# Attention on one core: score products of two heads alternate between the row halves of TensorE's array, with the softmax still head by head

## The chip, the cores and the metric

The kernel runs on one core of one Trainium2 chip. The time is the device time of one execution in microseconds (us). The core's engines are TensorE (matrix products into PSUM, eight banks of 512 float32 columns on 128 partitions), VectorE, ScalarE, GpSimd and the queues that issue DMAs. Each runs its own list in program order; semaphores order them against one another. GpSimd doesn't touch PSUM in this kernel.

## The reference, cut to what matters

Four graph layers work on x (384 nodes, 1024 features), each on the normalised input, and each is added to x. The change lies in the first, an attention over all pairs of nodes with 16 heads of 64 features:

```python
h = jnp.maximum(_layernorm(x, axis=-1), 0.0)
q = h @ wq.T + bq;  q2 = (q @ wiq.T + biq).reshape(N, H, D).transpose(1, 0, 2)
# k2 and v2 likewise
scores = jnp.einsum('hnd,hmd->hnm', q2, k2) * scale + mask[None]
attn = jax.nn.softmax(scores, axis=-1)
out = jnp.einsum('hnm,hmd->hnd', attn, v2)
out = out.transpose(1, 0, 2).reshape(N, OUT_F)
x = x + out @ wo.T + bo
```

The other three layers (a graph convolution, a mean aggregation with two weight pairs, a sparse weight) follow it and are as before.

## The kernel before, in words

Every float32 operand of a product is split in a high and a low part, and a product is three: high x high, low x high, high x low (`mm3`, L1158 to L1160), all into one PSUM bank. `q2` and `k2` (in the buffers `c_act` and `d_act`) hold two heads per block of 128 partitions: the even head in partitions 0 to 63, the odd one in 64 to 127. A score product therefore uses 64 of the array's 128 rows.

The attention has these steps for head h, with t and j over the three tiles of 128 nodes:

- `scores(h)`, TensorE: three tiles into banks 0 to 2, three products each of 64 x 384. Tile t waits until the mask step has read tile t of head h-1 (`sc_read`).
- `mask_scores(h)`, VectorE L910: adds the mask, writes to one of three buffers (`prob`), and takes the row's extremum.
- `exps(h)`, ScalarE L624: exponential in place, with the row sum.
- `row_sums(h)`, VectorE L915: reciprocal of the sums.
- the scaling by it, GpSimd L476: three tiles.
- `turn_probs(h)`, TensorE L1263: nine transposes of 128 x 128 into banks 3 to 5.
- `probs_hi(h)`, ScalarE L630, and `probs_lo(h)`, VectorE L920: high and low part of the turned tiles.
- `attend(h)`, TensorE: nine products of 128 x 384 into bank 6 or 7, by turns (the "values" below).
- `heads_hi(h)`, ScalarE L636, and `heads_lo(h)`, VectorE L927: the head's 64 rows with their bias, split into `q2`, which is the input of the output projection.

The order of each engine's list is written out by hand. In TensorE's loop an iteration is scores(h+3), turn_probs(h+1), attend(h). The scores of heads 0, 1 and 2 are computed ahead of it, in the three places between the last V products (L == 5, i == PAIRS - 1). Behind the loop stands the output projection (L == 6), whose first tile waits for the last head's low part before its 22nd product; its weights are flipped, split and used in a ring of four slots.

## Time and profile before

| what | value |
|---|---|
| time, median of 3 runs | 633.37 us (632.35 to 634.84) |
| the profiled execution: its time, its span | 633.36 us, 631.4 us |
| TensorE busy | 605.7 us, 96% of the span |
| share of TensorE in the chain that ended last | 88% |
| the attention loop, first turn to the output projection | 242.27 to 308.79 us of the span |
| granted TensorE clock, mean | 0.989 |

The times are from the span's start. In a view in order of time, a product's duration reaches past the start of the next one, as products are pipelined; what a product costs in a stream is the distance from its start to the next start. An instruction that stands merged (x9) shows the start of the first. "64\*128 64x384" is a product whose stationary operand has 64 rows and 128 columns and whose moving operand has 64 rows and 384 columns.

### The profile page before, as it was taken

The page shows a single profiled execution, that of the slowest core. Times are in us where ns is not written, and L with a number is a line of the kernel's source. Part 1 is how long each engine was busy: PE and PEld are TensorE (multiplying, and loading weights), DVE is VectorE, ACT ScalarE, POOL GpSimd, SP SyncE. Part 2 cuts the span into 40 slices and gives each one's busy share as a digit, 9 for nine tenths or more (in the row PEclk, how much of TensorE's full clock was granted, in tenths as well). Part 3 has the DMA queues.
Part 4 walks back from the last instruction along what each step waited for, and adds up shares of the span by engine and source line. Part 5 has one row for each costly group of instructions (what it writes and reads, how often), then busy time and mean ns, then how long its engine had stood idle before and what let it go on. Part 6 is the DMA issues. An engine that isn't in the chain of part 4 may idle for free.

```text
span 631.4 us, 9475 instructions
## 1 busy us (share of the span) xinstructions
PE 605.7 (96%) x3522; PEld 567.6 (90%) x3522; DVE 411.1 (65%) x791; ACT 271.4 (43%) x465; POOL 197.4 (31%) x203
## 2 busy tenths in 40 slices
PE   3899999999999999999999999999989999999996
PEld 3799999999998998888999999988869999988885
DVE  6899996767777657787886764423587333535354
ACT  5332235333344446787525455522354333524201
POOL 4148888864299944334101000000020000000013
PEclk9799999999999989999999999999989999999999
DMA  9996566699974592000174455344251443353002
GB/s 236 393 196 122 104 126 118 128 212 242 237 161 132 93 160 36 1 1 1 29 172 101 78 157 157 123 153 132 86 99 34 134 134 127 110 197 109 25 16 86
DMA packets 107931, 78.23 MB, mean 124 GB/s; under 512 B 46329, under 2 KB 101476, under 8 KB 107504
## 3 DMA queue, kind: packets, MB, share of 16 engines
q1 hardware_dynamic: 95872, 62.21, 36.6%
q0 software_dynamic: 11808, 15.42, 13.6%
q8 instruction: 26, 0.43, 0.3%
q14 instruction: 17, 0.14, 0.1%
q10 hardware_dynamic: 208, 0.03, 0.0%
HBM read 70.68 MB, written 6.96 MB: 123 GB/s over the span
## 4 chain that ended last, share of the span: by engine, by line
PE 88%; DVE 7%; ACT 2%; DMA 1%; issue 1%; SPq 0%; DVEq 0%; ACTq 0%
PE ps L1158 27%; PE ps L1159 27%; PE ps L1160 27%; PE ps L1263 3%; PE ps L1352 1%; DVE stats L783 1%; DMA x_sb<-in_x_dram 1%; PE ps L1195 1%; PE ps L1422 1%; DVE x_sb L1072 1%; DVE b_lo L1063 1%; DVE ring_lo L779 1%; PE ps L1367 0%; ACT ring_hi L510 0%; DVE b_lo L816 0%
## 5 line engine op out<-in xcount | busy, mean ns | idle before, releaser
L1158 PE MATMUL ps<-a_hi,ring_hi 128*128 128x384 f32 (+1 forms) x352 | 120.3, 342 | 0.5 <-ACT idx L580 0.5
L1159 PE MATMUL ps<-a_hi,ring_lo 128*128 128x384 f32 (+1 forms) x352 | 119.2, 339 | 0.0
L1160 PE MATMUL ps<-a_lo,ring_hi 128*128 128x384 f32 (+1 forms) x352 | 118.9, 338 | 0.0
L777 DVE TENSOR_TENSOR ring_lo<-raw,ring_hi 128x1024 fp32r<-128x1024 f32 (+2 forms) x56 | 67.2, 1218 | 54.6 <-ACT ring_hi L505 54.4
L428 POOL DMA_INDIRECT cells<-rows,place x48 | 74.9, 1561 | 33.7 <-DVE rows L885 19.3
L505 ACT ACTIVATE ring_hi<-raw 128x1024 fp32r<-128x1024 f32 (+2 forms) x56 | 57.5, 1047 | 58.5 <-PE ps L1160 58.5
L779 DVE TENSOR_TENSOR ring_lo<-ps,ring_hi 128x1024 fp32r<-128x1024 f32 x56 | 67.3, 1204 | 6.1 <-ACT ring_hi L510 5.9
L770 DVE STREAM_TRANSPOSE ps<-raw 128x1024 f32<-128x1024 f32 x56 | 70.0, 1251 | 0.3
L1158 PEld LDWEIGHTS ps<-a_hi,ring_hi 128*128 128x128 f32 (+1 forms) x352 | 67.1, 191 | 0.9 <-ACT idx L580 0.6
L1159 PEld LDWEIGHTS ps<-a_hi,ring_lo 128*128 128x128 f32 (+1 forms) x352 | 67.2, 191 | 0.1
L1160 PEld LDWEIGHTS ps<-a_lo,ring_hi 128*128 128x128 f32 (+1 forms) x352 | 67.1, 191 | 0.1
L1159 PE MATMUL ps<-ring_hi,d_act 128*128 128x512 f32 (+1 forms) x168 | 65.4, 389 | 0.0
L1158 PE MATMUL ps<-b_hi,ring_hi 128*128 128x384 f32 x192 | 64.7, 337 | 0.0
L510 ACT ACTIVATE ring_hi<-ps 128x1024 fp32r<-128x1024 f32 x56 | 56.9, 1021 | 17.1 <-PE ps L1160 9.2
L1160 PE MATMUL ps<-b_lo,ring_hi 128*128 128x384 f32 x192 | 64.2, 334 | 0.0
L1159 PE MATMUL ps<-b_hi,ring_lo 128*128 128x384 f32 x192 | 64.1, 334 | 0.0
L1158 PE MATMUL ps<-ring_hi,c_act 128*128 128x256 f32 (+2 forms) x168 | 55.3, 329 | 0.0
L1160 PE MATMUL ps<-ring_lo,c_act 128*128 128x256 f32 (+2 forms) x168 | 55.2, 328 | 0.0
L493 POOL TENSOR_TENSOR x_sb<-x_sb,mask 128x384 f32<-128x384 f32 (+1 forms) x6 | 7.6, 1284 | 150.2 <-ACT tmp L750 146.2
L611 ACT ACTIVATE b_hi<-ps,bias 128x384 fp32r<-128x384 f32 (+1 forms) x24 | 14.0, 582 | 61.4 <-PE ps L1160 61.4
L693 ACT ACTIVATE tmp<-ps,bias 128x384 f32<-128x384 f32 (+1 forms) x20 | 11.6, 581 | 61.3 <-PE ps L1160 61.3
L1158 PE MATMUL ps<-ring_hi,d_act 128*128 128x512 f32 x96 | 37.6, 391 | 0.0
(216 smaller groups left out, 1293.5 us busy)
## 6 DMA issues: line engine op xcount, KB each, us to landing
raw<-in_L_gnn_W_dram SPq DMA_DIRECT2D x22, 512.0 KB, 3.8
raw<-in_L_gnn_W_self_dram SPq DMA_DIRECT2D x16, 512.0 KB, 4.6
raw<-in_L_gnn_W_neigh_dram SPq DMA_DIRECT2D x16, 512.0 KB, 4.5
cells<-d_act POOLq DMA_DIRECT2D x3, 1729.5 KB, 10.3
raw<-in_L_gnn_wq_dram SPq DMA_DIRECT2D x32, 128.0 KB, 6.1
raw<-in_L_gnn_wiq_dram SPq DMA_DIRECT2D x32, 128.0 KB, 5.5
raw<-in_L_gnn_wk_dram SPq DMA_DIRECT2D x32, 128.0 KB, 2.6
raw<-in_L_gnn_wik_dram SPq DMA_DIRECT2D x32, 128.0 KB, 2.9
```

The costliest lines, as they stand in the source:

```text
L428: eng.indirect_dma_start(cells[c][:, :], bass.IndirectOffsetOnAxis(place[:, g:g + 1], 0), rows[:, g, :], None, bounds_check=N * N + P - 1, ...
L505: eng.activation(d, r, ACT.Copy).then_inc(w_hi, 1)
L510: eng.activation(ring_hi[:, s, :], flipped(s), ACT.Copy).then_inc(w_hi, 1)
L611: eng.activation(LAYER_OUT[L][0][:, bass.ds(o, 1), :], src_, ACT.Identity, bias=bias[:, row]).then_inc(acc_hi, 1)
L693: eng.activation(t, ps[0:rows, 4 + n % 2, 0:N], ACT.Relu, bias=bias[0:rows, b:b + 1]).then_inc(m_r, 1)
L770: eng.transpose(to, raw[:, s, :].rearrange("p (b k r) -> p k b r", b=QUADS, r=QW)).then_inc(turned_up, 1)
L777: eng.tensor_tensor(d, r, as32(h), ALU.subtract).then_inc(w_lo, 1)
L779: eng.tensor_tensor(ring_lo[:, s, :], flipped(s), as32(ring_hi[:, s, :]), ALU.subtract).then_inc(w_lo, 1)
L1158: eng.matmul(out_, l[0], r[0], start=first, stop=False)
L1159: eng.matmul(out_, l[1], r[0], start=False, stop=False)
L1160: return eng.matmul(out_, l[0], r[1], start=False, stop=last)
L1263: tr = eng.transpose(ps[:, 3 + j, t * P:(t + 1) * P], prob(h, t, slice(j * P, (j + 1) * P)), ident[:, :])
```

## The change

Scores are now computed in blocks: `score_block(g, t)` holds the six products of tile t of heads 2g and 2g+1, in the order high x high of both, low x high of both, high x low of both, so that neighbours in the list use different halves of the array's rows. A block writes two banks; four banks (0 to 3) hold two blocks. The turns move to banks 4 to 6, and the values have one bank, 7. There are four probability buffers instead of three (the fourth is `cells_own`, free by then), and the scores of four heads instead of three are computed ahead of the loop.

The loop goes by pairs. TensorE: turns(2g), block 0 of pair g+2, values(2g-1), turns(2g+1), block 1, values(2g), block 2. Masks, exponentials, reciprocals, scalings and high and low parts of the turned tiles are the same operations as before, in another order.

The output of a head is treated differently: VectorE adds the bias and writes the sum to a buffer in SBUF (`head_sum`), and the split in high and low is made for two heads at once, on 128 partitions, by GpSimd (`heads_hi`, `heads_lo`), among its scalings. Only the last pair is split by ScalarE and VectorE. The values of head h wait for the sum of head h-1, which frees bank 7.

```diff
-    AHEAD = 3
+    AHEAD = 4
...
+            scale_probs(0)
+            scale_probs(1)
+            for g in range(H // 2 - 1):
+                scale_probs(2 * g + 2)
+                if g:
+                    heads_hi(g - 1)
+                scale_probs(2 * g + 3)
+                if g:
+                    heads_lo(g - 1)
+            heads_hi(H // 2 - 2)
+            heads_lo(H // 2 - 2)
...
+            def heads_hi(g):
+                eng.wait_ge(o_sum, 2 * g + 2)
+                eng.tensor_copy(q2[0][:, g, :], heads_out[g % 2]).then_inc(o_hi, 1)
+
+            def heads_lo(g):
+                eng.wait_ge(o_hi, g + 1)
+                eng.tensor_tensor(q2[1][:, g, :], heads_out[g % 2], as32(q2[0][:, g, :]),
+                                  ALU.subtract).then_inc(o_lo, 1)
...
+                    for g in range(H // 2):
+                        exp_of(2 * g + 2, 0)
+                        exp_of(2 * g + 2, 1)
+                        probs_hi(2 * g)
+                        exp_of(2 * g + 2, 2)
+                        exp_of(2 * g + 3, 0)
+                        exp_of(2 * g + 3, 1)
+                        probs_hi(2 * g + 1)
+                        exp_of(2 * g + 3, 2)
+                    eng.wait_ge(o_sum, H)
+                    eng.activation(q2[0][:, H // 2 - 1, :], heads_out[(H // 2 - 1) % 2], ACT.Copy).then_inc(end_hi, 1)
...
+            def mask_block(g, t):
+                if g < H // 2:
+                    for p in range(2):
+                        h, bank = 2 * g + p, 2 * ((NT * g + t) % 2) + p
+                        eng.wait_ge(sc_up, 2 * (NT * g + t) + p + 1)
+                        if h >= AHEAD and t == 0:
+                            eng.wait_ge(pt_up, (h - AHEAD + 1) * NT)
...
+            def head_sum(h):
+                g, r = h // 2, slice(h % 2 * D, h % 2 * D + D)
+                eng.wait_ge(pv_up, h + 1)
+                if g >= 2:
+                    eng.wait_ge(o_lo, g - 1)
+                b = ROWS["iv"] + g
+                eng.tensor_scalar(heads_out[g % 2][r, :], ps[r, 7, 0:N], bias[r, b:b + 1], None,
+                                  ALU.add).then_inc(o_sum, 1)
...
+                    for g in range(H // 2):
+                        probs_lo(2 * g)
+                        row_sums(2 * g + 2)
+                        if g:
+                            head_sum(2 * g - 1)
+                        mask_block(g + 2, 0)
+                        probs_lo(2 * g + 1)
+                        row_sums(2 * g + 3)
+                        mask_block(g + 2, 1)
+                        head_sum(2 * g)
+                        mask_block(g + 2, 2)
+                    head_sum(H - 1)
+                    eng.wait_ge(end_hi, 1)
...
-            def scores(h):
-                r = slice(D * (h % 2), D * (h % 2) + D)
-                for t in range(NT):
-                    if h >= 1:
-                        eng.wait_ge(sc_read, (h - 1) * NT + t + 1)
-                    mm3(ps[:, t, 0:N], [q[r, h // 2, t * P:(t + 1) * P] for q in q2], [k[r, h // 2, :] for k in k2],
-                        True, True).then_inc(sc_up, 1)
+            def score_block(g, t):
+                if g < H // 2:
+                    n = NT * g + t
+                    if n >= 2:
+                        eng.wait_ge(sc_read, 2 * (n - 1))
+                    for j, (a, b) in enumerate(((0, 0), (1, 0), (0, 1))):
+                        for p in range(2):
+                            r = slice(D * p, D * p + D)
+                            mm = eng.matmul(ps[:, 2 * (n % 2) + p, 0:N], q2[a][r, g, t * P:(t + 1) * P],
+                                            k2[b][r, g, :], start=j == 0, stop=j == 2)
+                            if j == 2:
+                                mm.then_inc(sc_up, 1)
...
-                if h >= 2:
-                    eng.wait_ge(o_lo, h - 1)
+                if h:
+                    eng.wait_ge(o_sum, h)
...
-                        scores(t)
+                        for g, n in (((0, 0), (0, 1)), ((0, 2), (1, 0)), ((1, 1), (1, 2)))[t]:
+                            score_block(g, n)
...
-                    turn_probs(0)
-
-                    for h in range(H):
-                        if h + AHEAD < H:
-                            scores(h + AHEAD)
-                        if h + 1 < H:
-                            turn_probs(h + 1)
-                        attend(h, h % 2)
+                    for g in range(H // 2):
+                        turn_probs(2 * g)
+                        score_block(g + 2, 0)
+                        if g:
+                            attend(2 * g - 1)
+                        turn_probs(2 * g + 1)
+                        score_block(g + 2, 1)
+                        attend(2 * g)
+                        score_block(g + 2, 2)
+                    attend(H - 1)
```

How the lists move. TensorE's list in the loop before, from the last tile of scores(4) (`d_act`, `c_act` are k2 and q2) over turns(2) (`prob_own`) to the first values of head 1 (`b_hi`, `b_lo` are the turned probabilities, `a_hi`, `a_lo` is V):

```order
1196 L1158 MATMUL ps<-d_act,c_act 128x384 [waits sc_read]
1197 L1159 MATMUL ps<-d_act,c_act 128x384
1198 L1160 MATMUL ps<-d_act,c_act 128x384
1199 L1263 MATMUL ps<-ident,prob_own 128x128 [waits p_ready,pt_lo]
1200 L1263 MATMUL ps<-ident,prob_own 128x128 [waits p_ready] x2
1201 L1263 MATMUL ps<-ident,prob_own 128x128 [waits pt_lo]
1202 L1263 MATMUL ps<-ident,prob_own 128x128 x2
1203 L1263 MATMUL ps<-ident,prob_own 128x128 [waits pt_lo]
1204 L1263 MATMUL ps<-ident,prob_own 128x128 x2
1205 L1158 MATMUL ps<-b_hi,a_hi 128x384 [waits pt_lo]
```

The same place now, from the third block of pair 2 over turns(2) and the first block of pair 3 to the values of head 1:

```order
1168 L1294 MATMUL ps<-d_act,c_act 128x384 [waits sc_read]
1169 L1294 MATMUL ps<-d_act,c_act 128x384 x5
1170 L1306 MATMUL ps<-ident,prob_own 128x128 [waits p_ready,pt_lo]
1171 L1306 MATMUL ps<-ident,prob_own 128x128 [waits p_ready] x2
1172 L1306 MATMUL ps<-ident,prob_own 128x128 [waits pt_lo]
1173 L1306 MATMUL ps<-ident,prob_own 128x128 x2
1174 L1306 MATMUL ps<-ident,prob_own 128x128 [waits pt_lo]
1175 L1306 MATMUL ps<-ident,prob_own 128x128 x2
1176 L1294 MATMUL ps<-d_act,c_act 128x384 [waits sc_read]
1177 L1294 MATMUL ps<-d_act,c_act 128x384 x5
1178 L1196 MATMUL ps<-b_hi,a_hi 128x384 [waits pt_lo,o_sum]
1179 L1197 MATMUL ps<-b_hi,a_lo 128x384
```

Scores stand in blocks of six with one wait, after the turns too, and the values wait for `o_sum`. VectorE's list before, one head: reciprocal, three masks (each with the instruction that reads its extremum), low part of a head's output, low parts of the turned tiles:

```order
315 L915 RECIPROCAL rinv<-rs 128x3 [waits exp_done]
316 L910 ISA tmp,nmx<-ps,mask 128x384 [waits sc_up]
317 L910 ISA nmx 128x1
318 L910 ISA tmp,nmx<-ps,mask 128x384 [waits sc_up]
319 L910 ISA nmx 128x1
320 L910 ISA tmp,nmx<-ps,mask 128x384 [waits sc_up]
321 L910 ISA nmx 128x1
322 L927 SCALAR_TENSOR_TENSOR c_act<-ps,bias,c_act 64x384 [waits o_hi]
323 L920 TENSOR_TENSOR b_lo<-ps,b_hi 128x384 [waits pt_hi] x3
```

VectorE's list now, the first half of pair g = 2 (L955 is `head_sum`, L935 the mask, L946 the low part of the turned tiles):

```order
365 L946 TENSOR_TENSOR b_lo<-ps,b_hi 128x384 [waits pt_hi] x3
366 L941 RECIPROCAL rinv<-rs 128x3 [waits exp_done]
367 L955 TENSOR_SCALAR tmp<-ps,bias 64x384 [waits o_lo,pv_up]
368 L935 ISA prob_own,nmx<-ps,mask 128x384 [waits pt_up,sc_up]
369 L935 ISA nmx 128x1
370 L935 ISA cells_own,nmx<-ps,mask 128x384 [waits pt_up,sc_up]
371 L935 ISA nmx 128x1
372 L946 TENSOR_TENSOR b_lo<-ps,b_hi 128x384 [waits pt_hi] x3
```

The step on a head's output waits for TensorE itself (`pv_up`) instead of ScalarE's high part, and masks and low parts alternate. The end of the loop on VectorE now, pairs 6 and 7 (L973 is the low part of the last pair, L791 the flip of the next weights):

```order
422 L946 TENSOR_TENSOR b_lo<-ps,b_hi 128x384 [waits pt_hi] x3
423 L941 RECIPROCAL rinv<-rs 128x3 [waits exp_done]
424 L955 TENSOR_SCALAR tmp<-ps,bias 64x384 [waits o_lo,pv_up]
425 L946 TENSOR_TENSOR b_lo<-ps,b_hi 128x384 [waits pt_hi] x3
426 L955 TENSOR_SCALAR tmp<-ps,bias 64x384 [waits o_lo,pv_up]
427 L946 TENSOR_TENSOR b_lo<-ps,b_hi 128x384 [waits pt_hi] x3
428 L955 TENSOR_SCALAR tmp<-ps,bias 64x384 [waits o_lo,pv_up] x2
429 L973 TENSOR_TENSOR c_act<-tmp,c_act 128x384 [waits end_hi]
430 L791 STREAM_TRANSPOSE ps<-raw 128x8x4x32 [waits landed2,w_lo]
```

The sum of head 12 stands behind the reciprocal of head 15, and the sum of head 14 behind the low parts of head 15's turned tiles.

## Rows read from the trace of the kernel before

**Rows 1.** Page, section 1: busy us of each engine (share of the span) xinstructions.
```profile
PE 605.7 (96%) x3522; PEld 567.6 (90%) x3522; DVE 411.1 (65%) x791; ACT 271.4 (43%) x465; POOL 197.4 (31%) x203
```

**Rows 2.** Stretches: from:to, length, each engine's busy us, TensorE clock, DMA share, GB/s.
```profile
231.10:235.60 4.50, 4.50 (x25) 4.42 (x24) 0.74 (x4) 1.73 (x6) 0.00 (x0) 0.62 1.18 208
...
249.70:294.50 44.80, 44.80 (x272) 39.80 (x271) 35.83 (x111) 36.23 (x100) 16.95 (x31) 1.00 0.00 1
```

**Rows 3.** Order of time, TensorE, one head of the loop: start us, us, instruction.
```profile
265.55 0.34 PE L1160 MATMUL ps<-b_lo,a_hi 128*128 128x384 f32 x1
265.82 0.44 PE L1158 MATMUL ps<-d_act,c_act 64*128 64x384 f32 x1
266.10 0.33 PE L1159 MATMUL ps<-d_act,c_act 64*128 64x384 f32 x1
...
267.31 0.34 PE L1160 MATMUL ps<-d_act,c_act 64*128 64x384 f32 x1
267.58 1.20 PE L1263 MATMUL ps<-ident,tmp 128*128 128x128 f32 x9
268.54 0.42 PE L1158 MATMUL ps<-b_hi,a_hi 128*128 128x384 f32 x1
...
270.31 0.44 PE L1158 MATMUL ps<-d_act,c_act 64*128 64x384 f32 x1
```

**Rows 4.** Order of time, TensorE's weight loads at the first scores.
```profile
229.34 0.18 PEld L1158 LDWEIGHTS ps<-d_act,c_act 64*128 64x128 f32 x1 [1.11 <-DVE ring_lo L779]
229.45 0.19 PEld L1159 LDWEIGHTS ps<-d_act,c_act 64*128 64x128 f32 x1
229.63 0.18 PEld L1160 LDWEIGHTS ps<-d_act,c_act 64*128 64x128 f32 x1
```

**Rows 5.** Order of time, TensorE: first turns of the loop, and turns(14) after values(12).
```profile
242.27 1.21 PE L1263 MATMUL ps<-ident,tmp 128*128 128x128 f32 x9
243.41 0.44 PE L1158 MATMUL ps<-d_act,c_act 64*128 64x384 f32 x1
...
301.57 1.14 PE L1263 MATMUL ps<-ident,prob_own 128*128 128x128 f32 x9
302.47 0.42 PE L1158 MATMUL ps<-b_hi,a_hi 128*128 128x384 f32 x1
```

**Rows 6.** Order of time, TensorE, the first place between the V products.
```profile
229.34 0.44 PE L1158 MATMUL ps<-d_act,c_act 64*128 64x384 f32 x1 [0.90 <-DVE ring_lo L779]
...
231.11 0.38 PE L1158 MATMUL ps<-ring_hi,b_hi 128*128 128x256 f32 x1
```

**Rows 7.** Order of time, VectorE and then ScalarE, the same head of the loop.
```profile
266.92 0.18 DVE L915 RECIPROCAL rinv<-rs 128x3 f32<-128x3 f32 x1 [0.86 <-ACT tmp L624]
267.02 0.53 DVE L910 CUSTOM_DVE_ANT_0 prob_own<-ps,mask 128x384 f32<-128x384 f32 x1
...
268.42 0.61 DVE L927 SCALAR_TENSOR_TENSOR c_act<-ps,bias,c_act 64x384 fp32r<-64x384 f32 x1
268.95 1.47 DVE L920 TENSOR_TENSOR b_lo<-ps,b_hi 128x384 fp32r<-128x384 f32 x3
...
268.17 1.26 ACT L630 ACTIVATE b_hi<-ps 128x384 fp32r<-128x384 f32 x3 [0.81 <-PE ps L1263]
269.30 0.63 ACT L624 ACTIVATE prob_own<-prob_own,nmx 128x384 f32<-128x384 f32 x1
```

**Rows 8.** Order of time, GpSimd: a head's scalings, and a two-input operation (mask building).
```profile
262.57 1.71 POOL L476 TENSOR_SCALAR tmp<-tmp,rinv 128x384 f32<-128x384 f32 x3 [2.62 <-DVE rinv L915]
...
224.13 1.01 POOL L467 TENSOR_TENSOR mask<-mask,tmp 128x384 f32<-128x384 f32 x1
```

**Rows 9.** Order of time, TensorE and VectorE: the first products and transpose behind the loop.
```profile
308.79 0.28 PE L1158 MATMUL ps<-ring_hi,c_act 128*128 128x256 f32 x1
308.91 0.28 PE L1159 MATMUL ps<-ring_hi,c_act 128*128 128x256 f32 x1
...
310.25 1.26 DVE L770 STREAM_TRANSPOSE ps<-raw 128x1024 f32<-128x1024 f32 x1
```

More of the change, by code:

```diff
@@ L121, in gnn_stack @@
         stage = wedge[0:G, :, :].rearrange("p t n -> p (t n)")
-        prob_tiles = [tmp[:, j * NT * N:(j + 1) * NT * N] for j in range(2)] + [prob_own[:, :]]
+        prob_tiles = [tmp[:, j * NT * N:(j + 1) * NT * N] for j in range(2)] \
+            + [prob_own[:, :], cells_own[:, 0:NT * N]]
+        heads_out = [tmp[:, (2 * NT + j) * N:(2 * NT + j + 1) * N] for j in range(2)]
         code = [wedge[:, 2, P + j * G:P + (j + 1) * G] for j in range(2)]
@@ L265, in gnn_stack @@
         pv_up = sem("pv_up")
+        o_sum = sem("o_sum")
+        end_hi = sem("end_hi")
+        end_lo = sem("end_lo")
         o_hi = sem("o_hi")
@@ L905, in turned_out @@
                                          ALU.subtract).then_inc(acc_free, 1)
-            def mask_scores(h):
-                for t in range(NT):
-                    eng.wait_ge(sc_up, h * NT + t + 1)
-                    eng.tensor_tensor_reduce(prob(h, t), ps[:, t, 0:N], mask[:, t, :], -SCALE, -FAR, ALU.add, ALU.min,
-                                             stat(nmx, h, t)).then_inc(sc_read, 1)
+            def mask_block(g, t):
[5 more added lines that the diff above has]
+                            eng.wait_ge(pt_up, (h - AHEAD + 1) * NT)
+                        eng.tensor_tensor_reduce(prob(h, t), ps[:, bank, 0:N], mask[:, t, :], -SCALE, -FAR, ALU.add,
+                                                 ALU.min, stat(nmx, h, t)).then_inc(sc_read, 1)
@@ L913, in row_sums, with probs_lo @@
             def row_sums(h):
-                eng.wait_ge(exp_done, h * NT + NT)
-                eng.reciprocal(stat(rinv, h), stat(rs, h)).then_inc(rinv_ready, 1)
-            def probs_lo(h, par):
+                if h < H:
+                    eng.wait_ge(exp_done, h * NT + NT)
+                    eng.reciprocal(stat(rinv, h), stat(rs, h)).then_inc(rinv_ready, 1)
+            def probs_lo(h):
                 for j in range(NT):
                     eng.wait_ge(pt_hi, h * NT + j + 1)
-                    eng.tensor_tensor(b_t[1][:, par * NT + j, :], ps[:, 3 + j, 0:N],
-                                      as32(b_t[0][:, par * NT + j, :]), ALU.subtract).then_inc(pt_lo, 1)
@@ L923, in heads_lo @@
-            def heads_lo(h, pair, par):
-                r = slice(D * par, D * par + D)
-                eng.wait_ge(o_hi, h + 1)
-                b = ROWS["iv"] + pair
-                eng.scalar_tensor_tensor(q2[1][r, bass.ds(pair, 1), :], ps[r, 6 + par:7 + par, 0:N],
-                                         bias[r, b:b + 1], as32(q2[0][r, bass.ds(pair, 1), :]), ALU.add,
-                                         ALU.subtract).then_inc(o_lo, 1)
+                    eng.tensor_tensor(b_t[1][:, h % 2 * NT + j, :], ps[:, 4 + j, 0:N],
+                                      as32(b_t[0][:, h % 2 * NT + j, :]), ALU.subtract).then_inc(pt_lo, 1)
@@ L934, in _ @@
-                    probs_lo(0, 0)
-                    for h in range(H):
-                        if h + 2 < H:
-                            row_sums(h + 2)
-                        if h + AHEAD < H:
-                            mask_scores(h + AHEAD)
-                        if h:
-                            heads_lo(h - 1, (h - 1) // 2, (h - 1) % 2)
-                        if h + 1 < H:
-                            probs_lo(h + 1, (h + 1) % 2)
-                    heads_lo(H - 1, (H - 1) // 2, (H - 1) % 2)
+                    for g in range(H // 2):
[9 more added lines that the diff above has]
+                        mask_block(g + 2, 2)
@@ L1333, in _ @@
                     eng.wait_ge(v_lo, PAIRS * NT)
-                    turn_probs(0)
-                    for h in range(H):
-                        if h + AHEAD < H:
-                            scores(h + AHEAD)
-                        if h + 1 < H:
-                            turn_probs(h + 1)
-                        attend(h, h % 2)
+                    for g in range(H // 2):
[8 more added lines that the diff above has]
+                    attend(H - 1)
             def aggregate(n, act, parts):
```

65 lines of the change are left out of this document (31 added, 34 removed).

## The prediction

> **What bounds the kernel now.** I read the page first: TensorE is busy for 96% of the span, VectorE for 65%, ScalarE 43%, GpSimd 31% [rows 1]. The chain of waits is nearly all TensorE, so I went to the stage that is changed, first by its stretches, then instruction by instruction. In the attention loop TensorE has no idle time: 44.80 of 44.80 us in ten heads, VectorE and ScalarE 36 each, GpSimd 17, at a granted clock of 1.00 [rows 2]. One head takes 265.82 to 270.31 = 4.49 us [rows 3], and that is TensorE's own list: nine score products, nine turns (transposes), nine value products. VectorE waits 0.86 us per head at the reciprocal for ScalarE, and ScalarE 0.81 us for the turns [rows 7]. So in this loop a microsecond off TensorE comes off the time until VectorE's list is full.
>
> **TensorE's prices** [rows 3]. The scores run from 265.82 to 267.58, 1.76 us: the first takes 0.28 until the next starts, then seven intervals of 0.173 (266.10 to 267.31), and the last 0.27 until the first turn. The turns take 0.96 (0.106 each), the values 1.77 (268.54 to 270.31). The extra on the first score is its weight load, which nothing hides: loads start at 229.34 and 229.45, so one lasts 0.11, and the third starts when the first product has streamed, 229.63 [rows 4]. The last value product before scores takes 0.27 (265.55 to 265.82) instead of 0.173: entering the half-height shape costs 0.10. After turns, entering costs more: 242.27 to 243.41 is 1.14 where 0.96 is usual, 0.18 [rows 5]. Turns that follow values take 0.90 (301.57 to 302.47) [rows 5]; values that are followed by turns, 1.67 by the same subtraction.
>
> **What the change does to them.** Score products of heads 2g and 2g+1 alternate between partitions 0-63 and 64-127, in blocks of six. No row of before shows two products in different halves in a row, so the interval d between starts in such a stream is unknown. Bounds: 0.173 (they run one after another, as now) and 0.069 on average over a block (two together, three times: 2 x 0.173 / 5). Between them lies the turns' 0.106: that is the row nearest to a stream in which each product is shorter than its load, and the load of 0.11 sets the pace. I take 0.106, since six products bring six loads and rows 3 and 4 never show one load beside another.
>
> A block is 0.107 + 5d + 0.27: 0.91 (0.72; 1.24). A pair of heads now holds: two lots of turns, 0.96 and 0.90, each followed by scores, + 2 x 0.18 = 2.22; values 1.67 and 1.77 = 3.44; three blocks. Sum 2.22 + 3.44 + 2.72 = 8.38 us, against 2 x 4.48 = 8.96 (44.80 / 10 per head). The third entry and exit per pair is in it. Gain 0.58 per pair (1.13; serial: loss 0.43).
>
> The Trainium skill, page TensorEngine Tiling (Array Packing), Key Properties, says that a change of tiling mode drains TensorE, while a change of tile within a mode does not. The drain speaks against blocks of six; the trace agrees, with 0.10 and 0.18 per entry.
>
> **The loop, from the first turn to the output projection.** Before: 242.27 to 308.79 = 66.5 us [rows 5, 9].
> After: g=0 has only one lot of values: 8.38 - 1.67 = 6.7, + 0.3 because turns(1) wait for probs_lo(0), which now stands on VectorE behind the last four masks: 7.0. g=1 to 5: 5 x 8.38 = 41.9. g=6 and 7 have no scores: four lots of turns (0.96 + 3 x 0.90) and five of values (5 x 1.67) = 12.0, and two waits. Values(13) need head_sum(12) in the one bank that is left for values; it stands behind reciprocal(15), which waits for the last exponential of head 15: 0.4. Values(15) need head_sum(14), which comes after probs_lo(15): 1.2. Together 13.6. Sum 62.5, gain 4.0 (7.2; serial: loss 1.7, since there the 0.3 is hidden).
>
> **Ahead of the loop** the three places between the V products hold twelve score products instead of nine: 0.107 + 11d + 0.27 = 1.54 against 229.34 to 231.11 = 1.77 [rows 6]. Gain 0.23 each, 0.7 in all (1.6; serial: loss 1.5). The wait of 0.90 for the low part of the weights stands ahead of the first place as before [rows 6]. After it the granted clock is 0.62 for 4.5 us [rows 2]; its 24 products at the 0.12 of rows 9 would be 2.9, so about 1.5 us hang on it, and I leave it as it is, with 1.5 either way in the range.
>
> **Do the others keep up with 8.38?** VectorE per pair: two reciprocals 0.2, six masks of 0.47 (267.02 to 268.42, three), six probs_lo of 0.50 (1.47 for three), two head sums. Those are new; bounds are the 0.53 of the heads' low part (268.42 to 268.95) and nothing below a 0.47 mask, I take 0.53: 0.2 + 2.8 + 3.0 + 1.1 = 7.1 [rows 7]. It must wait for values(2g-1) with head_sum(2g-1) and has 1.2 us for that. ScalarE loses both heads_hi: six copies, 1.13 for three, and six exponentials of 0.62 = 6.0 [rows 7]. GpSimd: six scalings 3.4, one copy between 0.57 (a scaling) and 1.01, one subtraction with two inputs 1.01: 5.0 to 5.4 [rows 8]. Its heads_hi(g) and heads_lo(g) are queued among the scalings: at worst a scaling comes 1.0 late, but turns(2g+2) start some 5 us after their reciprocal. So the splits cost nothing; without that cover each pair would pay about 1 us. I place a PSUM reuse the same way: score block n waits for the masks of block n-2, a whole value stage earlier.
>
> **Behind the loop.** Head 15 is now sum, ScalarE copy, VectorE subtraction: about 0.15 + 0.53 + 0.42 + 0.50 and a gap after each, 1.8 us after the last values against 310.25 - 308.79 = 1.46 [rows 9]. It is needed at the 22nd product of the projection, 21 x 0.12 (308.79 to 308.91) = 2.5 us in, so it costs nothing. VectorE's first weight transpose comes 0.4 later, for a pair of units that TensorE wants 8.6 us in.
>
> **Sum.** The profiled execution took 633.36, its span 631.4, and the median is 633.37, so changes are added to the median. 4.0 + 0.7 = 4.7: **628.7 us**. No DMA is moved.
>
> **Rivals.**
> 1. Two at a time: loads in different halves also overlap, d = 0.069. For it: each half has its own partitions of weights and moving data. Against: in rows 3 and 4 each load starts after the one before. The sum is 7.2 + 1.6 = 8.8: 624.6. Then a pair is 7.83, still over VectorE's 7.1.
> The Trainium skill, same page and section, has tiles executing weight loads and products in parallel; by that rule the sum is this rival's. No row here shows it.
> 2. The halves don't overlap (the change doesn't do what it says): d = 0.173, and what is left is eight more entries and exits. For it: score products on one half have the full 0.173 today. Sum -1.7 - 1.5: 636.6.
> 3. Slower by exposure: a change of half hides no load at all, as for the first score after values, d = 0.28 [rows 3]. There are 18 blocks of 5 and 3 of 11 intervals = 123; the sum is -4.7 + 123 (d - 0.106). It turns positive at d = 0.144, passes 0.5% (3.2 us, what a measurement of this kernel can tell from no change) at 0.170, and at 0.28 gives +16.7: 650. Against: within one half, loads are hidden from the second product on.
> 4. The chains take it back: one bank for values and both engines on tighter lists (a head sum held up by a reciprocal in every pair, not only in the last): 0.4 to 0.5 a pair, 632. Against: 1.2 us of slack on VectorE.
>
> **Chances.** Forecast 45% (own range 626.5 to 630.5; 5 of the 45 end within 0.5%), rival 1 27%, rival 2 15% (half within, half slower, as 636.6 is just at the bound), rival 3 7%, rival 4 6% (mostly within). That makes faster 0.68, same 0.18, slower 0.14. The range reaches over rival 1, less the 1.3 us beyond it, and up to rival 2's near side: 623.3 to 636.0.
>
> **What would show it.** Start to start in a score block: 0.106 on average (forecast), pairs at almost the same time then 0.173 (rival 1), 0.173 throughout (rival 2), 0.28 (rival 3). A block from its first product to the next operation: 0.91. A pair of heads: 8.4 us. TensorE without idle time in g=1 to 5, 0.4 and 1.2 us of waiting near the end, first turn at about 241.6. The forecast is wrong if TensorE idles in the middle of the loop, if VectorE's head sums last much over 0.6, or if the granted clock falls below 1.00 in it.

## The result and the profile after

The changed kernel takes 623.0 us (median of 4 runs, 622.08 to 623.78), the kernel before 633.3 in the same session (632.35 to 634.84). The ratio is 0.984, 95% interval 0.982 to 0.987: 10.3 us faster, 5.7 us beyond the forecast of 628.7 and below the low end of its range. The profiled execution has a span of 620.6 us, against 631.4.

The engines' busy time, from the page of the kernel after (the answer to [rows 1]), shows where to look. TensorE loses 12.8 us with the same 3522 instructions, most of it because more of its products overlap, and some by the clock (below); ScalarE loses 8, GpSimd gains 10, VectorE stands still.

```profile
PE 592.9 (96%) x3522; PEld 552.5 (89%) x3522; DVE 410.8 (66%) x792; ACT 263.4 (42%) x450; POOL 207.8 (33%) x217
```

Ahead of the loop, TensorE in order of time in the kernel after: start, length, instruction. L1294 are the score products, L1196 to L1198 the projection's and the values' products, L1306 the turns.

```profile
229.27 1.32 PE L1294 MATMUL ps<-d_act,c_act 64*128 64x384 f32 x12 [0.90 <-DVE ring_lo L800]
230.51 0.39 PE L1196 MATMUL ps<-ring_hi,b_hi 128*128 128x256 f32 x1
...
233.58 1.32 PE L1294 MATMUL ps<-d_act,c_act 64*128 64x384 f32 x12
237.89 1.32 PE L1294 MATMUL ps<-d_act,c_act 64*128 64x384 f32 x12
239.13 0.33 PE L1306 MATMUL ps<-ident,tmp 128*128 128x128 f32 x1
```

A place of twelve score products takes 1.24 us (229.27 to 230.51), where nine took 1.77 [rows 6]. From the first score to the first turn it is 9.86 us; before it was 229.34 [rows 6] to 242.27 [rows 5] = 12.93. That is 3.07 less, 1.6 of it in the three places (3 x 0.53). The rest is the clock. The stretch from the first place to the second, in the same kernel, with the granted clock as the third number from the end:

```profile
229.27:233.58 4.31, 4.31 (x36) 3.93 (x37) 2.34 (x9) 2.23 (x5) 0.00 (x0) 1.00 1.13 209
```

It stays at 1.00, where [rows 2] had 0.62 behind the first place. So the half-speed stretch, worth about 1.5 us, is not in this execution.

One pair of heads in the middle of the loop, TensorE in order of time, in the kernel after:

```profile
260.89 0.79 PE L1294 MATMUL ps<-d_act,c_act 64*128 64x384 f32 x6
261.62 1.20 PE L1306 MATMUL ps<-ident,prob_own 128*128 128x128 f32 x9
262.75 0.80 PE L1294 MATMUL ps<-d_act,c_act 64*128 64x384 f32 x6
263.47 0.44 PE L1196 MATMUL ps<-b_hi,a_hi 128*128 128x384 f32 x1
...
265.17 1.14 PE L1306 MATMUL ps<-ident,cells_own 128*128 128x128 f32 x9
266.24 0.80 PE L1294 MATMUL ps<-d_act,c_act 64*128 64x384 f32 x6
266.97 0.45 PE L1196 MATMUL ps<-b_hi,a_hi 128*128 128x384 f32 x1
...
268.76 0.45 PE L1294 MATMUL ps<-d_act,c_act 64*128 64x384 f32 x2
```

A block of six lasts 0.73 us (260.89 to 261.62; 262.75 to 263.47), and the pair 7.87 (260.89 to 268.76); two heads before took 2 x 4.48 = 8.96. The last products of the loop, with VectorE's head sums (L955) and ScalarE's last copy (L670) around them:

```profile
296.46 0.44 PE L1196 MATMUL ps<-b_hi,a_hi 128*128 128x384 f32 x1 [0.70 <-DVE tmp L955]
...
298.15 0.28 PE L1196 MATMUL ps<-ring_hi,c_act 128*128 128x256 f32 x1
298.35 0.62 DVE L955 TENSOR_SCALAR tmp<-ps,bias 64x384 f32<-64x384 f32 x1 [1.95 <-PE ps L1198]
...
299.01 0.52 ACT L670 ACTIVATE c_act<-tmp 128x384 fp32r<-128x384 f32 x1 [4.18 <-DVE tmp L955]
```

The loop now runs from 239.13 to 298.15 = 59.0 us; before it was 242.27 to 308.79 = 66.5 [rows 5, 9], 7.5 more. Behind the loop, 322.45 us are left to the end of the span against 322.6. The spans' 10.8 us are thus 7.5 in the loop, 1.6 in the three places, 1.5 of clock, and 0.2 at the two ends.

### The profile page after: what moved, and what is told of

It is laid out like the page before. It is cut to its first block, busy times and chain, and to the rows that moved or that the text cites. A ratio compares the mean times of both kernels' runs of the same rounds, so it can differ in the third digit from the quotient of the medians.

```text
span 620.6 us, 9503 instructions
## 1 busy us (share of the span) xinstructions
PE 592.9 (96%) x3522; PEld 552.5 (89%) x3522; DVE 410.8 (66%) x792; ACT 263.4 (42%) x450; POOL 207.8 (33%) x217
## 3 DMA queue, kind: packets, MB, share of 16 engines
q0 software_dynamic: 11808, 15.42, 13.6%
## 4 chain that ended last, share of the span: by engine, by line
PE 87%; DVE 8%; ACT 2%; issue 1%; DMA 1%; DVEq 0%; ACTq 0%
PE ps L1196 26%; PE ps L1197 26%; PE ps L1198 26%; PE ps L1306 3%; PE ps L1294 2%; DVE stats L804 2%; PE ps L1398 1%; DVE a_lo L844 1%; PE ps L1233 1%; PE ps L1468 1%; DVE x_sb L1110 1%; DVE b_lo L1101 1%; DVE ring_lo L800 1%; DMA x_sb<-in_x_dram 1%; PE ps L1413 0%
## 5 line engine op out<-in xcount | busy, mean ns | idle before, releaser
L1196 PE MATMUL ps<-a_hi,ring_hi 128*128 128x384 f32 (+1 forms) x352 | 119.9, 341 | 1.0 <-DVE a_lo L844 0.5
L1198 PE MATMUL ps<-a_lo,ring_hi 128*128 128x384 f32 (+1 forms) x352 | 118.6, 337 | 0.0
L791 DVE STREAM_TRANSPOSE ps<-raw 128x1024 f32<-128x1024 f32 x56 | 70.0, 1251 | 0.3
L1196 PEld LDWEIGHTS ps<-a_hi,ring_hi 128*128 128x128 f32 (+1 forms) x352 | 66.8, 190 | 1.4 <-issue 0.7
L1198 PEld LDWEIGHTS ps<-a_lo,ring_hi 128*128 128x128 f32 (+1 forms) x352 | 66.8, 190 | 0.1
L1196 PE MATMUL ps<-b_hi,ring_hi 128*128 128x384 f32 x192 | 64.7, 337 | 0.0
L1198 PE MATMUL ps<-b_lo,ring_hi 128*128 128x384 f32 x192 | 64.2, 334 | 0.0
L1196 PE MATMUL ps<-ring_hi,c_act 128*128 128x256 f32 (+2 forms) x168 | 55.3, 329 | 0.0
L1198 PE MATMUL ps<-ring_lo,c_act 128*128 128x256 f32 (+2 forms) x168 | 55.2, 328 | 0.0
L637 ACT ACTIVATE b_hi<-ps,bias 128x384 fp32r<-128x384 f32 (+1 forms) x24 | 14.0, 582 | 61.3 <-PE ps L1198 61.3
L513 POOL TENSOR_TENSOR adj<-adj,ident 128x128 fp32r<-128x128 f32 x3 | 1.3, 448 | 112.0 <-PE ps L1468 112.0
L714 ACT ACTIVATE tmp<-ps,bias 128x384 f32<-128x384 f32 (+1 forms) x20 | 11.6, 581 | 61.3 <-PE ps L1198 61.3
## 6 DMA issues: line engine op xcount, KB each, us to landing
cells<-d_act POOLq DMA_DIRECT2D x3, 1729.5 KB, 10.3
```

Of the source, the lines that this page charges most:

```text
L637: eng.activation(LAYER_OUT[L][0][:, bass.ds(o, 1), :], src_, ACT.Identity, bias=bias[:, row]).then_inc(acc_hi, 1)
L791: eng.transpose(to, raw[:, s, :].rearrange("p (b k r) -> p k b r", b=QUADS, r=QW)).then_inc(turned_up, 1)
L1196: eng.matmul(out_, l[0], r[0], start=first, stop=False)
L1198: return eng.matmul(out_, l[0], r[1], start=False, stop=last)
```

## The experiments

Times are medians; a ratio is to the kernel before, timed on the same chip. All edits but those of the two kernels named "before" and the shifted one are made to the kernel after.

**Do the halves overlap, and how?** The first run only puts the even and the odd head's products on two source lines.

> The changed kernel with the even and the odd head's score products on two source lines, so that the trace shows them apart; nothing else differs. If products and weight loads of the two halves overlap (theory A), starts come in pairs: even and odd head almost together, then 0.173 us, and the odd head's load starts before the even head's has lasted its 0.11. If one load at a time paces them (theory B, the forecast), all starts lie about 0.106 apart, and a block would last 0.91 from its first product to the next operation. The time is the changed kernel's, 623, or 624.5 if the half-speed stretch of the clock ahead of the loop comes back.

A block of its trace, TensorE in order of time (L1293 even head, L1296 odd head):

```profile
262.27 0.44 PE L1293 MATMUL ps<-d_act,c_act 64*128 64x384 f32 x1
262.28 0.44 PE L1296 MATMUL ps<-d_act,c_act 64*128 64x384 f32 x1
262.56 0.33 PE L1293 MATMUL ps<-d_act,c_act 64*128 64x384 f32 x1
262.56 0.33 PE L1296 MATMUL ps<-d_act,c_act 64*128 64x384 f32 x1
262.73 0.34 PE L1293 MATMUL ps<-d_act,c_act 64*128 64x384 f32 x1
262.73 0.34 PE L1296 MATMUL ps<-d_act,c_act 64*128 64x384 f32 x1
```

The products of this block start in pairs, 0.01 us apart at most, and their weight loads do so too:

```profile
262.27 0.18 PEld L1293 LDWEIGHTS ps<-d_act,c_act 64*128 64x128 f32 x1 [0.25 <-issue]
262.28 0.18 PEld L1296 LDWEIGHTS ps<-d_act,c_act 64*128 64x128 f32 x1
262.38 0.19 PEld L1293 LDWEIGHTS ps<-d_act,c_act 64*128 64x128 f32 x1
262.38 0.19 PEld L1296 LDWEIGHTS ps<-d_act,c_act 64*128 64x128 f32 x1
```

One exposed load, then steps of 0.173 for two products: rival 1, and not one load at a time. The run took 624.0 us.

Narrow products test the same from the other side: with a third of the columns a product should be shorter than its load, so that the loads set the pace. This kernel leaves out 256 of the 384 columns of every score.

```
-  ps[:, 2 * (n % 2) + p, 0:N], q2[a][r, ...], k2[b][r, g, :]
+  ps[:, 2 * (n % 2) + p, 0:P], q2[a][r, ...], k2[b][r, g, 0:P]
```

> The changed kernel with score products of 128 moving columns instead of 384 (two thirds of the scores are left out). A product of 128 columns streams for 0.053 and is shorter than its load of 0.107. If two halves load at the same time (theory A), a block is 0.107 + two intervals of about 0.107 + the last product and exit (0.27 - 0.107 = 0.16): 0.48 in all. If loads go one at a time and were only hidden by the long products (theory B), it is 0.107 + 5 x 0.107 + 0.16 = 0.80, longer than the 0.72 of the full products. The loop is no longer bound by TensorE alone, so the total is no test.

```profile
244.03 0.55 PE L1294 MATMUL ps<-d_act,c_act 64*128 64x128 f32 x6
244.51 0.33 PE L1306 MATMUL ps<-ident,prob_own 128*128 128x128 f32 x1
```

A block of its trace takes 0.48 us, as expected for two loads at a time; one at a time would make 0.80. The kernel took 618.3 us in all.

**Does the order inside a block matter?** The two loops change places, so that the list has three products of the even head and then three of the odd one.

```
-  for j, (a, b) in enumerate(((0, 0), (1, 0), (0, 1))):
-      for p in range(2):
+  for p in range(2):
+      for j, (a, b) in enumerate(((0, 0), (1, 0), (0, 1))):
```

> The changed kernel, but each block of six lists the even head's three score products and then the odd head's three. Theory A (the gain is the overlap of neighbours in different halves): only the pair at the seam overlaps; a block grows from 0.72 to about 1.07 (four intervals of 0.173 instead of two) and a place of twelve from 1.24 to 1.77: 18 x 0.35 + 3 x 0.53 = 7.9 us slower than the changed kernel, 631; 12 us slower if not even the seam overlaps. Theory C (the gain comes from the new order of the lists and the splits on GpSimd, not from the halves): within 1 us of the changed kernel, 623 to 624.

It takes 622.5 us (ratio 0.984, 0.981 to 0.986), no different from the kernel after, and its blocks take 0.73 to 0.74. My expectation missed by 8 us. The same order in the three places ahead of the loop alone:

> The changed kernel with products grouped by head in the three places ahead of the loop only; the loop alternates as in the changed kernel. The places grow from 1.24 to about 1.77 each, as long as before the change: +1.6 us. If the half-speed stretch depends on what stands in the first place, it comes back and adds 1.5 more, first turn 3 us later than in the changed kernel; if it doesn't, 1.6 later. The loop itself keeps its 59.0 us.

There too it does nothing: 622.4 us, places of 1.25 to 1.26. The starts in a grouped block show why.

> The kernel after with each block listing the even head's three products and then the odd head's three, the two heads on two source lines so that their starts can be told apart. The grouped block took 0.73 to 0.74 us in e2, as the alternating one. Theory A2 (TensorE works on the two row halves at the same time, and starts the odd head's products while the even head's are still under way, whatever the order within a block): the first products of both heads start within 0.02 us of each other, the second too, the third too; block 0.73. Theory A3 (a product of a half starts only when it is next in the list, and a product of the same half behind another needs 0.11 rather than 0.173 in a block): the odd head's three start after the even head's three, about 0.28 to 0.33 us later; block 0.73 as well.

The order in which a block of this kernel stands for TensorE (L1295 even head, L1298 odd head; it is one ahead of the loop, and those of the loop differ only by the wait on their first product), and below it a block of the loop from its trace (623.4 us):

```
1055 L1295 MATMUL ps<-d_act,c_act 128x384 x3
1056 L1298 MATMUL ps<-d_act,c_act 128x384 x3
```

```profile
261.68 0.44 PE L1295 MATMUL ps<-d_act,c_act 64*128 64x384 f32 x1
261.69 0.44 PE L1298 MATMUL ps<-d_act,c_act 64*128 64x384 f32 x1
...
261.96 0.33 PE L1295 MATMUL ps<-d_act,c_act 64*128 64x384 f32 x1
...
261.97 0.33 PE L1298 MATMUL ps<-d_act,c_act 64*128 64x384 f32 x1
...
262.14 0.34 PE L1295 MATMUL ps<-d_act,c_act 64*128 64x384 f32 x1
262.15 0.34 PE L1298 MATMUL ps<-d_act,c_act 64*128 64x384 f32 x1
262.42 1.20 PE L1310 MATMUL ps<-ident,prob_own 128*128 128x128 f32 x9
```

The odd head's first product starts 0.01 us after the even head's first, ahead of two products that stand before it in the list. The block's length says the same without the starts, once e10 below has shown that products of one half take 0.173 each in a block of six. If starts kept the order of the list, the odd head's first could start no earlier than the even head's third, 0.45 in (0.28 + 0.173); two more steps of 0.173 and the exit of 0.27 would make 1.07 us, and it took 0.73. The Trainium skill, page "TensorE: Matmul & The Clock Gate", section "The mechanism" of its part on packing small matmuls, states that weight loads can be pulled ahead of running products, and that the products themselves start and end strictly in program order. The trace differs from it for products in different row halves, and the trace decides. (The next section of that page of the Trainium skill, "Measured speedup vs the span model", adds about 4 ns for each further tile of a pack; the 0.01 us of the block of e1 agrees with that, and in its first place the pairs lie 0.01 to 0.03 apart.)

**Is the overlap the whole gain?** Now both heads' products are taken from partitions 0 to 63, all else as it is; the odd heads' own scores are left out.

```
-  r = slice(D * p, D * p + D)
+  r = slice(0, D)
```

> The kernel after with both heads' products taken from partitions 0 to 63 (the odd head's scores are then those of the even one; count, widths, banks and all other work stay). Theory A (the gain is the overlap of the two halves): every block is serial at 0.173 us a product as one head's nine were before: block of six 0.107 + 5 x 0.173 + 0.27 = 1.24 us (0.72 in after), twelve 2.28 (1.24 in after), so 18 x 0.52 = 9.4 us in the loop less up to 1 us of waits that go, and 3.1 us ahead of it: 634 to 636 us, slower than before by 1 to 3. If the half-speed stretch depends on how densely TensorE works there, it may come back and add 1.5 us: 637. Rival (the gain is the new order of work, fewer groups or banks): blocks stay near 0.75 and the time within 1 us of after, 623.

```profile
263.18 1.31 PE L1294 MATMUL ps<-d_act,c_act 64*128 64x384 f32 x6
264.42 0.44 PE L1196 MATMUL ps<-b_hi,a_hi 128*128 128x384 f32 x1
```

A block takes 1.24 us as expected, and the kernel 634.4 (ratio 1.004, 1.002 to 1.006). Without the overlap, the change is 2.2 us slower than the kernel before (632.2 there), and the overlap brings 11.7. Two profiles without the half-speed stretch (e10 and e16, below) have 403.2 and 400.4 us from the first place to the end of the span, 2.8 apart. What the new order costs was not taken apart by a run. An estimate: the loop has 18 blocks where it had 13 heads of scores, so five more entries and exits at the 0.39 that e4's expectation below reads from the trace, and the wait of 0.70 near the loop's end, 2.7 together. The next two split the 11.7; e14 leaves out the own scores of heads 1 and 3, e15 those of the odd heads from 5 on.

```
e14:  r = slice(D * p, D * p + D) if g >= 2 else slice(0, D)
e15:  r = slice(D * p, D * p + D) if g < 2 else slice(0, D)
```

> The kernel after with both heads' products from partitions 0 to 63 in the three places ahead of the loop alone (twelve products serial there; the scores of heads 1 and 3 are wrong). By theory A the three places lose 11 x 0.173 - 5 x 0.173 = 1.04 us each, 3.1 in all: 625.8. A rival, by which places are partly hidden behind something else: under 2 us. Clock: e10 ran the same places at full speed in its one profile; theory S1 would have it at half speed here (+1.5 us, 627.3), S3 perhaps.

> The kernel after with both heads' products from partitions 0 to 63 in the loop alone (heads 4 to 15; odd heads' scores are wrong). By theory A 18 blocks x 0.52 = 9.4 us less up to 1 us of waits that go: 631.1 to 632. With e14 it should add up to e10's 634.4, that is 11.7 us above after. Rival (losses depend on each other, or half of e10's loss is the clock): the two add up to less than 10 us.

They take 625.4 (ratio 0.991, 0.988 to 0.994) and 631.5 (0.998, 0.996 to 1.000). Against 622.7 for the kernel after (e12 below) that is 2.7 for the places, 8.8 for the loop, 11.5 together and 11.7 for both in one kernel: the two parts add up. These medians come from two chips; the traces give the split without that. From the first place to the first turn it is 12.98 us in e14 and in e10, and 9.86 in the kernel after: 3.1 for the places, as expected. The loop takes 67.8 in e15, 67.7 in e10 and 59.0 in the kernel after: 8.8 and 8.7.

**The clock ahead of the loop.** Two more profiles of the kernel before:

> The kernel before, profiled a second time, for the stretch of about 4.5 us at a granted clock of 0.62 behind the first place of scores. If the stretch belongs to the place's length (1.77 us of half-height products after a wait of 0.9), it is there again, and the first turn starts about 13 us after the last product ahead of that wait; if it is a matter of the execution, it may be absent or elsewhere, and the whole time is then 1.5 us lower, 632.

> The kernel before, a third profile. Theory S1 or S2 (the code brings the half-speed stretch): it is there again between the first and the second place, 6.3 us from one to the other. Theory S3 (chance): with a chance of a half or so it is missing, and that profile's span is 1.5 us shorter, about 629.5.

The second profile (632.9 us) has the half-speed stretch (first place 228.89, second 235.21: 6.32 us, as in the first profile). The third (630.4 us) has none, the same way taking 4.83 us at a clock of 1.00:

```profile
228.07:232.90 4.83, 4.83 (x34) 4.45 (x34) 1.80 (x7) 2.73 (x7) 0.00 (x0) 1.00 1.10 183
```

So it costs 1.5 us and comes in some executions only. Does it belong to the nine serial products? They were moved away from the first place in the kernel before:

```
   if t == 0:
       eng.wait_ge(w_lo, u + 4)
-  scores(t)
+  if t:
+      scores(t - 1)
   ...
+  scores(2)
   turn_probs(0)
```

> The kernel before with the scores of the first three heads each one place later: nothing at the first place (the idle 0.9 us before it stays, in front of the value projection's own products), head 0 at the second, head 1 at the third, head 2 right ahead of the first turns. Both profiles of before show TensorE at half speed (clock 0.50) for about 3.4 us beginning 1.8 to 2.4 us after the idle 0.9 us ends. Theory S1 (idle and nine half-array products in one stretch bring it): no half-speed stretch here, time about 1.5 us below before, 630.7, if the later masks cost nothing. Theory S2 (the idle alone or the projection's own products bring it): the stretch is still there, 632.2 or more. Theory S3 (it comes by chance): in either case nothing that a second profile would repeat.

It takes 639.8 (ratio 1.011, 1.008 to 1.014) and settles little: the clock stays at 1.00 behind the first two places, but VectorE now waits for a later head's scores before it makes the values' low parts, TensorE waits for those 2.3 us, up to 242.40, and from there, ahead of the first turn (245.57), the clock is at half. The stretch is missing at its old spot in this one profile, as it is in one of three of the kernel before. The two waits of TensorE in that stretch of its trace:

```profile
PE ps L1158 <- DVE a_lo L988: 2.3, 1, 2.3
PE ps L1158 <- DVE ring_lo L779: 0.9, 1, 0.9
```

Better evidence came from second profiles of e14 and e10, whose places are serial in the kernel after:

> The kernel of e14 (both heads' products from one half in the three places ahead of the loop) once more, for a second profile. Its timed runs were 625.0 to 625.9 five times and 628.4 and 629.1 twice, where after and e15 stay within 2 us. If the serial products ahead of the loop make the half-speed stretch possible and chance decides, this profile shows it with a chance of about a third, 1.5 us longer between the first and the second place; if the stretch belongs to before alone, never.

> The kernel of e10 (one half everywhere) once more, for a second profile. Its timed runs spread from 632.9 to 637.0, as those of before do (630.4 to 634.8), and as those of after and e15 do not. Same reading as for e17: half speed behind the first place with a chance of a half, or never.

Both have it (627.2 and 634.7 us; 6.81 us from place to place in e18, where e10 had 5.35). From the first place to the second in e14, then in its second profile, e17 (one stretch of each):

```profile
230.10:235.45 5.35, 5.35 (x37) 4.97 (x37) 2.34 (x9) 2.23 (x5) 0.00 (x0) 1.00 1.14 204
```

```profile
228.92:235.74 6.82, 6.82 (x37) 6.25 (x37) 2.42 (x9) 2.24 (x5) 0.00 (x0) 0.75 1.11 207
```

With serial score products at the first place, 4 of 7 profiles show the stretch (before 2 of 3, e14 and e17 1 of 2, e10 and e18 1 of 2). With both halves at once, none of 12 does (the kernel after twice, and ten variants of it). The timed runs point the same way, though not by themselves: before spreads from 630.4 to 634.8 us, e10 from 632.9 to 637.0, e14 from 625.0 to 629.1, but after only from 622.1 to 623.8 and e15, with halves at once in the places, from 631.2 to 632.3. The stretch is 1.5 of these 4 us. More arises elsewhere: the first place starts anywhere from 227.9 to 231.3 us in the profiles, and some profiles of both kernels have another half-speed stretch behind the loop, which cost 1.0 us in e17 and 0.2 at most in the others. So the overlap at the first place very likely takes the stretch away; why it comes in one execution and not the next stays open.

**The loop's other parts.** The third entry into half height per pair could be saved by putting block 1 right behind block 0:

```
   turn_probs(2 * g)
   score_block(g + 2, 0)
+  score_block(g + 2, 1)
   ...
   turn_probs(2 * g + 1)
-  score_block(g + 2, 1)
```

> The changed kernel with block 1 of a pair moved directly behind block 0 on TensorE, so that scores are entered twice per pair in the loop instead of three times. If an entry and exit costs what the trace shows (0.18 after turns, 0.107 for the bare load, 0.10 for the exit = 0.39), six pairs gain 2.3 us: 620.7. If VectorE (7.1 us of work per pair, by the sum of its rows) or the waits of blocks for the masks are the bound by now, the gain stays under 0.7: 622.3 to 623.5.

625.1 us (ratio 0.987, 0.985 to 0.990): 2.1 slower than the kernel after instead of faster. TensorE and VectorE in the trace of e4:

```profile
263.24 0.79 PE L1294 MATMUL ps<-d_act,c_act 64*128 64x384 f32 x6
263.47 0.54 DVE L935 CUSTOM_DVE_ANT_0 tmp<-ps,mask 128x384 f32<-128x384 f32 x1
...
263.95 0.55 DVE L935 CUSTOM_DVE_ANT_0 tmp<-ps,mask 128x384 f32<-128x384 f32 x1
...
264.55 0.79 PE L1294 MATMUL ps<-d_act,c_act 64*128 64x384 f32 x6 [0.52 <-DVE nmx L935]
```

The next block must wait until VectorE has masked the one before it and freed its bank: 0.52 to 0.68 us in five pairs, 2.8 in all. Two waits for head sums behind the last scores add 0.5. A pair takes 8.24 (264.55 to 272.79) instead of 7.87, with 0.55 of waiting in it, so beside the wait the merging saved about 0.2 and not the 0.39 of the expectation: the block behind the wait takes its full 0.72 (264.55 to 265.27), with a first load that nothing hides. The value stage between two blocks is what covers the masks.

The old way of splitting a head (ScalarE and VectorE from bank 7 for each head, nothing on GpSimd):

> The changed kernel with the heads' outputs split per head by ScalarE and VectorE as before the change (two steps on bank 7 instead of one sum), and none on GpSimd. If the split on GpSimd carries no gain of its own (theory A), the loop stays TensorE's and only the wait for bank 7 before the next values lengthens where there is no slack: 0 to +2 us, 623 to 625, most of it in the last two pairs. If the splits are what made the gain possible (theory C): 3 us or more slower, with TensorE waiting for the bank in every pair (ScalarE's list grows from 6.0 to 7.2 of 7.9 us).

625.5 us (ratio 0.989, 0.986 to 0.992), 2.5 slower. Its waits for the split are five, 2.5 us in all, the first at 286.18: every one lies behind the last scores, none in the pairs before. The largest:

```profile
299.32 0.45 PE L1182 MATMUL ps<-b_hi,a_hi 128*128 128x384 f32 x1 [1.31 <-DVE c_act L944]
```

So the new way, which frees bank 7 after one step of VectorE, pays in the tail alone, where no score block covers the two steps over ScalarE and VectorE. The tail's own wait, 0.70 us at 296.46 in the kernel after, was taken away with the last head's values in bank 3, first on top of e4 and then on the kernel after:

```
-  if h:                    # and bank 7 for every head
+  if 0 < h < H - 1:        # and bank 3 for the last head
       eng.wait_ge(o_sum, h)
```

> The kernel with merged blocks, and in addition the values of the last head in bank 3, which is free by then, so that they don't wait for the sum of head 14. In the changed kernel that wait is 0.70 us of idle TensorE. Expected: that wait gone, 0.7 to 0.8 us less than merged blocks alone, and about 3 us less than the changed kernel (620) if merging gives its 2.3.

> The kernel after with the last head's value products in bank 3 (free by then) instead of bank 7, so that they need not wait until VectorE has copied the head before out of bank 7: that wait is 0.70 us in the trace of after (296.46). It goes, and nothing else moves: 0.7 us faster than after, 622.3. Rival: VectorE is late there anyway (the last turned tile's lower part), and the wait moves to the same products: no change.

> The kernel after once more, beside e11 on the same chip, and a second profile of it. Median 623.0 within 0.5 us. If the half-speed stretch of before is tied to the code and not to chance, the stretch from the first to the second place of scores is again 4.3 us long with the granted clock at 1.00 (both profiles of before: 6.32 us, clock 0.62 in part).

On e4 it gives 624.0 (ratio 0.987, 0.986 to 0.989), the same ratio as e4 without it, so the medians, from two chips, don't show a gain; in the traces the loop takes 60.4 us instead of 61.3. On the kernel after it gives 621.5 (0.983, 0.980 to 0.985) beside 622.7 for the kernel after itself (0.985, 0.983 to 0.988): 1.2 us, and every one of its five runs (620.7 to 621.9) is below the lowest of the other (622.6). In the trace of e11 there is no wait left at those products, and the projection starts at once behind them:

```profile
296.23 0.61 DVE L955 TENSOR_SCALAR tmp<-ps,bias 64x384 f32<-64x384 f32 x1 [0.21 <-PE ps L1198]
...
297.59 0.28 PE L1196 MATMUL ps<-ring_hi,c_act 128*128 128x256 f32 x1
```

The loop takes 58.0 us instead of 59.0. That is more than the 0.70 listed as wait; part of the rest is probably the load that nothing hides behind a wait, 0.1. This is the fastest version, faster than both kernels.

## Why the prediction was wrong

- **The failed step: the interval d in the alternating stream.** I chose 0.106 between 0.069 and 0.173 because [rows 3, 4] never show one load beside another. Those rows hold products of one half only, and say nothing of the other. Measured: pairs at the same time, then 0.173 (e1), which is rival 1. A block took 0.73 (0.107 + 5 x 0.069 + 0.27 = 0.72), not 0.91; a pair 7.87, not 8.38 (rival 1: 7.83). That is 0.5 in each of six pairs, 3.1 us, and 0.3 in each of three places, 0.9. The rule quoted beside rival 1 from the Trainium skill, page "TensorEngine Tiling (Array Packing)", section Key Properties, that tiles load and multiply in parallel, agrees with this trace: loads of both halves at 262.27 and 262.28.
- **The turns' 0.106 was the wrong neighbour.** It is the pace of loads that need the whole array. "Nearest row" should have meant a row in which the two products could overlap at all; there was none, so the choice deserved less than 45%.
- **The half-speed stretch, left as is.** It was in the profile of before and not in that of after: 1.5 us more. The range had 1.5 either way for it, but its low end stopped at 623.3, short of rival 1 with this gain on top: 624.6 - 1.5 = 623.1, where the time came out.
- **Entries and exits** held: scores behind turns after values start at 266.24, 1.07 behind 265.17 (0.90 + 0.18 = 1.08). Rival 3 (exposure at each change of half) and rival 2 (no overlap) are excluded by the same starts. Rival 2's price was 0.4 to 1 us too large: e10, which is that case, came out 2.2 us above before by the medians and 2.8 by the traces, not 3.2. Its words speak of eight more entries and exits; the lists have five more (18 against 13).
- **The head of the loop** held: turns(1) wait 0.27 for the low parts, 0.3 was forecast.
- **The tail** was sized at 13.6, of which 0.4 for values(13), which did not wait, and 1.2 for values(15), which waited 0.70 and were some 0.9 late in all. It took 13.0 (285.16 to 298.15), so 0.6 of gain was missed. The place was right, the sizes too large.
- **VectorE, GpSimd and the splits** held. There is no idle time of TensorE in g=1 to 5, the head sum takes 0.53 from start to start, and GpSimd's copy 0.51, a little below my lower bound of 0.57. e5 corrects the reason: in the pairs even the old split would have been free, and not about 1 us each; the new one pays behind the last scores.
- **Rival 4** (chains take the gain back) fell for this kernel. It is real one step further on, in e4: 2.8 us of waits.
- **Behind the loop** held: the last lower part comes 1.9 us after the last values (1.8 forecast), and the projection's 22nd product doesn't wait. 322.45 us remain as before.

By terms: forecast 4.7. With d as measured the places bring 1.6 (0.9 more) and the pairs 3.1 more; the tail 0.6 more, less 0.1 elsewhere in the loop; the clock 1.5 more. That is 10.7, against 10.8 between the spans and 10.3 between the medians, in which some runs of before are without the half-speed stretch.

## What to carry to other kernels

Where two products need half of the array's rows each, put them on different row halves and list them near each other; alternating and in threes made no difference. Their weight loads and products run at the same time, and twelve of them cost 1.24 us where nine on one half cost 1.77. A bound of an unknown cost may only be drawn from rows in which the resource in dispute is used the same way; when no such row exists, give the case that a documented rule describes at least the weight of the nearest row. And place a block that reuses a bank where another stage of TensorE covers its reader: merging two blocks (e4) saved about 0.2 us beside 0.5 to 0.7 of waiting in each of five pairs.

## What the runs showed of the hardware that was not expected

- Products of different row halves do not keep the order of the list between the halves: with three and three in a row, both halves start 0.01 us apart (e9). In the places of twelve, listed in threes, the pairs follow each other every 0.17 to 0.18 us to the last (e9), and a place takes 1.25 to 1.26 (e8). How far ahead TensorE reaches was not measured beyond three products.
- Serial half-height products behind an idle 0.9 us were followed by a stretch at half of TensorE's clock (1.2 instead of 2.4 GHz, granted clock 0.50) in 4 of 7 profiles, for 1.5 us of loss; with both halves at once it is absent in 12 of 12. Before the clock fell, TensorE had waited 0.90 us for weights and then worked without a pause. It makes up 1.5 of the 4 us by which runs of such a kernel spread, and it belongs in a forecast as a chance, not as a constant.
